# A recommendation tower on one NeuronCore: another order of the engines' chunk work, and the widening as 64-row matmuls

## The chip, the cores and the metric

One core of one Trainium2 chip. The metric is the device time of one execution in microseconds; lower is better.

## What is computed

For each of 512 examples, 26 embedding rows of 64 floats are gathered and go, with 256 dense features, through an interaction stage and three top layers. Everything is float32.

```python
x = layer_norm(dense_t @ Wd.T, gd, bd)                       # [512, 128]
y = layer_norm(einsum('bnd,ed->bne', sparse_t, Ws), gs, bs)  # 26 rows of 64 -> 128
y = einsum('bne,pn->bep', y, Wsi)                            # 26 rows -> 32 tokens
y = swapaxes(layer_norm(y, gsi, bsi), 1, 2)
T = concatenate([x[:, None, :], y], axis=1)                  # 33 tokens of 128
Z = einsum('bnd,bmd->bnm', T, T)                             # Gram matrix
out = layer_norm(Z[:, TRIL_I, TRIL_J] @ Wl.T, gl, bl)        # 528 -> 512, 384 used
h = concatenate([out[:, :384] (rest 0), dense_t], axis=1)
h = relu(h @ W_top1 + b_top1); h = relu(h @ W_top2 + b_top2); y = h @ W_top3
```

## The kernel before

The batch is 4 tiles of 128 examples; a tile is 4 chunks of 32 examples (16 in each half of the tile). The 26 x 32 rows of a chunk lie in row groups of 128: chunk m=0 of a tile brings 4 groups (PAIRS), the others 3, each for two halves. Because LayerNorm's deviation of a row is a quadratic form of it, rows are scaled first and widened from 64 to 128 last. A chunk passes through these steps, each tied to the one before by a semaphore:

1. GpSimd (POOL) gathers 128 rows with one indirect DMA (L288), two per group: 104 in all, in order of chunks. From tile 1 on, the gathers of chunk (t, m) wait for mix_done of chunk (t-1, min(m+1, 3)).
2. TensorE (PE) turns the groups (transpose_rows, L356) into the bank p_rt, and ScalarE (ACT) moves them to rows_t (rows_out, L553).
3. PE multiplies by quad into p_q (quad_rows, L364). VectorE (DVE) makes the product with rows and its sum (L838, L841), ACT the root (row_root, L564), DVE its inverse and the scaled rows (L843, L845).
4. PE mixes the 26 rows to 32 tokens (mix_tables, L372) in p_mix; rows 0 to 63 of the result are the first half's, 64 to 127 the second half's. ACT moves each half in a 64-row copy to mix (mix_move, L558), which has a 65th row for the bias.
5. PE widens each half with one 65-row, 512-column matmul (widen, L382) into p_y, which has two banks, one for each half. ACT squares (square, L585), DVE sums (token_variance, L851), ACT takes the root (token_root, L590), DVE inverts (L857) and writes the tokens tok (make_tokens, L862). p_y is free for the next chunk when tok is made.
6. PE makes 32 small products (token_products, L393), 32 output columns each, so that four lie side by side in the array; ACT moves them (gram_move, L570).

After the last chunk of a tile come the tops: DVE reorders the Gram matrices (features and pair_features, L871 to L883), PE turns them (turn_features, L405 to L409), ACT moves them (features_out, L629), PE multiplies in four blocks of ten loads (interact, L420 and L422), ACT moves and squares (interactions_out, L635), then come top1 (L437), sum_squares and feature_variance (L887, L430), feature_root (L642), invert_deviation (L892), first_layer (L900, L903), relu1, top2 (L447), relu2, top3 (L456) and outputs.

A float32 matmul shows as two LDWEIGHTS and two MATMUL records. There is no planner: every engine runs a list written by hand, a function step(t, m) for each engine, and takes it strictly in that order. In the kernel before, step(t, m) on PE turns the rows of chunk (t, m), mixes the chunk one before, makes quad for (t, m), makes the token products of the chunk three before, and widens the chunk one before. On ACT, step moves the rows of (t, m), takes the token root of the chunk two before, moves the mix of the one before, takes the row root of (t, m), moves the Grams of the one three before and squares the one before. On DVE it makes the tokens of the chunk two before, scales the rows of (t, m), and sums the squares of the one before. The tops of a tile are spread over the next two tiles. Tiles 2 and 3 run in a loop (Fori), on each of PE, ACT and DVE. Setup work (dense_share, top_bias, turn_bias, extra_weights on PE; dense_move, bias_move, scale_top, add_bias, scale_pairs, centre_extra on ACT; dense_token, pair_sums, extra_sums on DVE) stands between the steps of tiles 0 and 1. After the loop each engine has a written tail, L518 on for PE.

Of the kernel before, what the change touches and what calls it, by code (L numbers as in the profile page):

```python
# [9 lines left out]
E = 128  # L10
# [50 lines left out]
def dlrm_tower(nc, table, ids, first, setup_a, setup_b, w_pairs, w_dense_token, w_top1, w_top1_dense, w_top2,  # L61
# [6 lines left out]
    with ctx:  # L68
# [22 lines left out]
        eps = part(F, f_at, 1)  # L91

# [6 lines left out]
        bs_row = part(A, a_at, E)[D_SP:D_SP + 1, :]  # L99
# [17 lines left out]
        ws_g = sb("ws_g", [D_SP + 1, E])  # L117
# [29 lines left out]
        mix = sb("mix", [D_SP + 1, 2, EX, PROJ])  # L147
# [30 lines left out]
        def sems(*names):  # L178
# [10 lines left out]
        wsi_ready, wsc_ready, quad_ready, wd_ready, proj_ready, bs_ready, select_ready, x_ready = sems(  # L189
            "wsi_ready", "wsc_ready", "quad_ready", "wd_ready", "proj_ready", "bs_ready", "select_ready", "x_ready")  # L190
# [11 lines left out]
        y_done, y_squared, y_red, y_rooted, y_inverted, tok_made, x_put, gram_done, gram_out = sems(  # L202
            "y_done", "y_squared", "y_red", "y_rooted", "y_inverted", "tok_made", "x_put", "gram_done", "gram_out")
# [18 lines left out]
        def back(t, m, k):  # L222
            return (t, m - k) if k <= m else (t - 1, m - k + CHUNKS)

        def real(t, m=0):

            return not isinstance(t, int) or 0 <= t < TILES
# [5 lines left out]
        def free_after(eng, sem, count):  # L233

            if not isinstance(count, int) or count > 0:
                eng.wait_ge(sem, count)

        def places(t):


            last = isinstance(t, int) and t == TILES - 1
            return (p_mix, p_rt, zc_last, h1_last) if last else (p_a, p_b, zc_loop, h1_loop)
# [52 lines left out]
        def _(pe):  # L295
# [6 lines left out]
            pe.matmul(p_q[D_SP:D_SP + 1, 0:PROJ], ones[0:N_SP, 0:1], wsi_c[:, :], start=True, stop=True)\  # L302
                .then_inc(col_sums, 1)
# [93 lines left out]
            def turn_features(t):  # L397
# [3 lines left out]
                if isinstance(t, int) and t == 0:  # L401
                    pe.wait_ge(wf_ready, 1)
# [4 lines left out]
                pe.matmul(to_b[0:1, 0:P], ones[:, 0:1], xt[:, bass.ds(t * P, P)], start=True, stop=True)  # L407
# [4 lines left out]
            def interact(t, blocks=range(4)):  # L412
# [3 lines left out]
                if isinstance(t, int) and t == 0:  # L416
# [42 lines left out]
            def step(t, m):  # L459
                before, third = back(t, m, 1), back(t, m, 3)  # L460
                if real(t):
                    transpose_rows(t, m)
                if m == 0 and isinstance(t, int) and t == 0:
                    dense_share(2)
                if real(*before):
                    mix_tables(*before)
                if m == 1 and real(t - 2):
                    feature_variance(t - 2)
                if m == 0 and real(t - 2):
                    interact(t - 2, [1, 2, 3])  # L470
                if m == 2 and real(t - 2):
                    top2(t - 2)
                if real(t):
                    quad_rows(t, m)
                if real(*third):
                    token_products(*third)
                if m == 3 and real(t - 1):
                    turn_features(t - 1)
                if m == 1 and real(t - 2):
                    top1(t - 2)  # L480
                if m == 2 and real(t - 2):
# [560 lines left out]
```

## Time and profile before

| what | value |
|---|---|
| median of 3 runs | 178.45 us (178.1 to 180.64) |
| span of the profiled execution | 177.5 us |
| its own time | not listed apart from the three runs; the median is 0.95 us over the span |
| instructions | 4366 |
| granted TensorE clock, mean | 0.952 |
| busy: PE, DVE, ACT, POOL | 153.7, 118.7, 89.9, 101.1 us |

The span runs from the first to the last instruction of one execution. PEld is the load of weights, which runs beside PE. A timeline row gives the start in us from the span's start, the duration, the engine and the line; a bracket says how long the engine was idle before it and what released it. A row that merges several instructions says x4.

### The profile page before, as it was taken

Reading aid. Unit: us, or ns where it says so; the run is one execution under the profiler, and the core shown is the slowest. Engines: PE = TensorE matmul, PEld = TensorE weight load, DVE = VectorE, ACT = ScalarE, POOL = GpSimd, SP = SyncE. Lnnn points to the kernel's source line nnn. Section 1 sums busy time; section 2 is a strip of 40 time slices with the busy share of each in tenths; the row PEclk is TensorE's granted clock in tenths of the full one; section 3 lists DMA queues with packets and bytes.
Section 4 is the critical chain, followed back from the end, with each engine's and each line's share of the span. In section 5 each row is a group of like instructions: output and inputs, shape, how many; then the busy total and the mean of one; then the engine's idle time right before and its main releaser. Section 6 shows DMA issues by size and latency. Waiting matters only on the chain.

```text
span 177.5 us, 4366 instructions
## 1 busy us (share of the span) xinstructions
PE 153.7 (87%) x1798; PEld 114.6 (65%) x1798; DVE 118.7 (67%) x224; ACT 89.9 (51%) x201; POOL 101.1 (57%) x109
## 2 busy tenths in 40 slices
PE   2499796889699958875999999999999997989984
PEld 2244360758183655745979787696978764879972
DVE  2289896456858768933248889865888986675250
ACT  3014254555554758592256467655556766333242
POOL 3777777777777777777777777777774000000000
PEclk9999999686999969995699999999999999999999
DMA  5994601011111111111111110111111000000000
GB/s 107 382 350 140 213 17 30 22 33 22 30 28 30 29 29 29 26 25 26 33 23 33 22 33 22 33 25 29 29 23 22 0 0 4 0 4 0 0 4 0
DMA packets 5265, 8.46 MB, mean 48 GB/s; under 512 B 1889, under 2 KB 2273, under 8 KB 5122
## 3 DMA queue, kind: packets, MB, share of 16 engines
q0 software_dynamic: 3328, 3.41, 9.1%
q1 hardware_dynamic: 1922, 4.83, 7.9%
q8 instruction: 11, 0.18, 0.4%
q14 instruction: 4, 0.03, 0.1%
HBM read 8.23 MB, written 0.00 MB: 46 GB/s over the span
## 4 chain that ended last, share of the span: by engine, by line
POOL 33%; PE 28%; DVE 16%; issue 14%; ACT 5%; DMA 2%; DVEq 0%; ACTq 0%
POOL rows L288 33%; PE p_a L420 5%; PE p_y L382 3%; PE p_b L447 3%; PE p_mix L372 3%; DVE y_var L851 3%; PE p_q L364 2%; DVE tok L862 2%; DVE q_var L841 2%; PE p_mix L420 2%; DVE prod L838 2%; DVE z_sum L887 2%; PE p_g L393 2%; PE p_a L437 2%; DMA rows<-in_table,idx 1%
## 5 line engine op out<-in xcount | busy, mean ns | idle before, releaser
L288 POOL DMA_INDIRECT rows<-in_table,idx x104 | 100.5, 966 | 31.7 <-issue 31.4
L382 PE MATMUL p_y<-mix,ws_g 65*128 65x512 f32 x64 | 31.9, 622 | 0.9 <-DVE tok L862 0.9
L372 PE MATMUL p_mix<-proj,rows 128*128 128x192 f32 (+4 forms) x128 | 23.8, 336 | 0.0
L851 DVE TENSOR_REDUCE y_var<-sq 128x16 f32<-128x512 f32 x32 | 20.4, 675 | 3.8 <-ACT sq L585 3.8
L558 ACT ACTIVATE mix<-p_mix 64x512 f32<-64x512 f32 x32 | 18.8, 588 | 7.1 <-PE p_mix L372 6.6
L372 PEld LDWEIGHTS p_mix<-proj,rows 128*128 128x128 f32 x128 | 22.2, 217 | 0.1
L862 DVE TENSOR_TENSOR tok<-p_y,y_inv 128x512 f32<-128x512 f32 x32 | 20.6, 685 | 1.1
L356 PEld LDWEIGHTS p_rt<-setup_a_sb,rows 128*128 128x128 f32 x52 | 6.5, 151 | 21.1 <-issue 11.0
L356 PE MATMUL p_rt<-setup_a_sb,rows 128*128 128x128 f32 x52 | 9.5, 299 | 12.0 <-DMA rows<-in_table,idx 12.0
L585 ACT ACTIVATE sq<-p_y 128x512 f32<-128x512 f32 x32 | 17.8, 589 | 1.9 <-PE p_y L382 1.9
L382 PEld LDWEIGHTS p_y<-mix,ws_g 65*128 65x128 f32 x64 | 11.2, 196 | 10.2 <-issue 7.9
L553 ACT ACTIVATE rows_t<-p_rt 128x384 f32<-128x384 f32 (+1 forms) x16 | 8.2, 514 | 15.1 <-PE p_rt L356 15.0
L364 PE MATMUL p_q<-quad,rows_t 128*128 128x128 f32 x104 | 15.8, 294 | 0.0
L838 DVE TENSOR_TENSOR prod<-p_q,rows 128x384 f32<-128x384 f32 (+1 forms) x16 | 9.3, 578 | 9.4 <-PE p_q L364 9.1
L364 PEld LDWEIGHTS p_q<-quad,rows_t 128*128 128x128 f32 x104 | 14.4, 210 | 0.5 <-issue 0.5
L857 DVE RECIPROCAL y_inv<-y_std 128x32 f32<-128x32 f32 x16 | 5.6, 352 | 13.2 <-ACT y_std L590 13.2
L420 PEld LDWEIGHTS p_a<-zt,wp 128*128 128x128 f32 x96 | 13.0, 207 | 1.8 <-issue 1.7
L420 PE MATMUL p_a<-zt,wp 128*128 128x128 f32 x96 | 14.0, 292 | 0.0
L393 PE MATMUL p_g<-tok 128*32 128x34 f32 x1024 | 13.5, 199 | 0.4 <-DVE tok L862 0.3
L393 PEld LDWEIGHTS p_g<-tok 128*32 128x32 f32 x1024 | 11.1, 109 | 3.5 <-issue 1.2
L564 ACT ACTIVATE q_std<-q_var,first_sb 128x6 f32<-128x6 f32 (+1 forms) x16 | 4.8, 299 | 16.4 <-DVE q_var L841 16.4
L570 ACT ACTIVATE grams<-p_g 128x272 f32<-128x272 f32 x16 | 10.2, 636 | 2.8 <-PE p_g L393 2.6
(142 smaller groups left out, 212.8 us busy)
## 6 DMA issues: line engine op xcount, KB each, us to landing
rows<-in_table,idx POOLq DMA_INDIRECT x104, 2.4
w<-in_w_top SPq DMA_DIRECT2D x5, 256.0 KB, 3.4
wp<-in_w_pairs SPq DMA_DIRECT2D x1, 1024.0 KB, 9.1
dn<-in_dense SPq DMA_DIRECT2D x1, 512.0 KB, 4.9
w_d<-in_w_top_dense SPq DMA_DIRECT2D x1, 512.0 KB, 6.8
setup_a_sb<-in_setup_a SPq DMA_DIRECT2D x1, 503.0 KB, 5.8
setup_b_sb<-in_setup_b SPq DMA_DIRECT2D x1, 479.0 KB, 7.6
first_sb<-in_first SPq DMA_DIRECT2D x1, 144.5 KB, 2.2
```

Of the source, the lines that this page charges most:

```text
L288: pool.indirect_dma_start(out=rows[:, g, half, :], out_offset=None, in_=table, in_offset=bass.IndirectOffsetOnAxis(ap=idx[:, t, c:c + 1], ...
L356: mm = pe.transpose(p_rt[:, i * P:(i + 1) * P], rows[:, g, :, :].rearrange("p h d -> p (h d)"), ident)
L364: mm = pe.matmul(p_q[:, i * P:(i + 1) * P], rows_t[:, i, :], quad[:, :], start=True, stop=True)
L372: mm = pe.matmul(p_mix[:, lo:hi], rows[:, g, :, :].rearrange("p h d -> p (h d)"), proj[:, g, j0:j1, :], start=(i == 0), stop=(i == len(NEE ...
L382: pe.matmul(p_y[:, half * COLS:(half + 1) * COLS], ws_g[:, :], mix[:, half, :, :].rearrange("p b q -> p (b q)"), start=True, stop=True)\
L393: mm = pe.matmul(p_g[32 * j:32 * j + 32, s * GRAM:(s + 1) * GRAM], tok[:, m % 2, b, 2:GRAM], tok[:, m % 2, b, :], start=True, stop=True)
L420: pe.matmul(to[:, o * P:(o + 1) * P], wp[:, c, o * P:(o + 1) * P], zt[:, c, :], start=(c == 0), stop=False)
L558: act.activation(mix[0:D_SP, half, :, :].rearrange("p b q -> p (b q)"), p_mix[half * D_SP:(half + 1) * D_SP, :], ACT.Copy).then_inc(mix_ou ...
L585: act.activation(sq[:, half * COLS:(half + 1) * COLS], p_y[:, half * COLS:(half + 1) * COLS], ACT.Square, scale=float(PROJ) ** -0.5).then_ ...
L838: dve.tensor_tensor(prod[:, 0:k, :, :], p_q[:, 0:k * P].rearrange("p (g h d) -> p g h d", h=2, d=D_SP), here, ALU.mult).then_inc(prod_done, 1)
L851: dve.tensor_reduce(y_var[:, half * EX:(half + 1) * EX], sq[:, half * COLS:(half + 1) * COLS].rearrange("p (b q) -> p b q", q=PROJ), AX.X, ...
L862: dve.tensor_tensor(tok[:, m % 2, b, 2:GRAM], p_y[:, half * COLS:(half + 1) * COLS].rearrange("p (b q) -> p b q", q=PROJ), y_inv[:, b].uns ...
```

## The change

The widening changes: mix becomes one tile of 128 rows, moved with one 128-row copy, and ws_g holds the weights twice, in rows 0 to 63 and 64 to 127. Each half is then multiplied with 64 rows of the array, in two pieces of 256 columns, in the order piece 0 half 0, piece 0 half 1, piece 1 half 0, piece 1 half 1. The bias no longer comes from a 65th row: ACT writes it into both banks of p_y ahead of the matmuls (seed_tokens), which add to it (start=False).

The order changes on every engine: mix, widening and squares of chunk (t, m) are in its own step, the token products, token root, tokens and Gram move of a chunk come one step later, and the tops of a tile lie in the next tile, with top2, relu2, top3 and outputs in the first step of the one after it. The tables' gathers and what they wait for stay as they are. The loop over tiles 2 and 3 is written out, and the setup work is put in other places between the steps. Cut to its core:

```diff
-        ws_g = sb("ws_g", [D_SP + 1, E])
+        ws_g = sb("ws_g", [P, E])
+        seed = sb("seed", [P, PROJ])
...
-        mix = sb("mix", [D_SP + 1, 2, EX, PROJ])
+        mix = sb("mix", [P, COLS])
...
             def widen(t, m):
 
-                for half in range(2):
-                    pe.wait_ge(mix_out, 2 * n(t, m) - 1 + half)
-                    free_after(pe, tok_made, 2 * n(t, m) - 3 + half)
-                    pe.matmul(p_y[:, half * COLS:(half + 1) * COLS], ws_g[:, :],
-                              mix[:, half, :, :].rearrange("p b q -> p (b q)"), start=True, stop=True)\
-                        .then_inc(y_done, 1)
+                pe.wait_ge(mix_out, n(t, m))
+                for piece in range(2):
+                    for half in range(2):
+                        if piece == 0:
+                            pe.wait_ge(y_seeded, 2 * n(t, m) - 1 + half)
+                        d, lo = slice(half * D_SP, (half + 1) * D_SP), piece * COLS // 2
+                        mm = pe.matmul(p_y[:, half * COLS + lo:half * COLS + lo + COLS // 2], ws_g[d, :],
+                                       mix[d, lo:lo + COLS // 2], start=False, stop=True, skip_group_check=True)
+                        if piece == 1:
+                            mm.then_inc(y_done, 1)
...
             def step(t, m):
-                before, third = back(t, m, 1), back(t, m, 3)
...
+                u = t - 1
+                transpose_rows(t, m)
+                if t == 0 and m == 0:
                     dense_share(2)
+                if m == 1 and real(u):
+                    turn_features(u)
+                if m == 2 and real(u):
+                    interact(u, [2])
+                if m == 3 and real(u):
+                    feature_variance(u)
+                quad_rows(t, m)
+                if m == 0 and real(u - 1):
+                    top2(u - 1)
+                if m == 1 and real(u):
+                    interact(u, [0, 1])
+                if m == 2 and real(u):
+                    interact(u, [3])
+                if m == 3 and real(u):
+                    top1(u, [0, 1, 2])
+                mix_tables(t, m)
+                if m == 3 and real(u):
+                    top1(u, [3])
+                if real(*before(t, m)):
+                    token_products(*before(t, m))
+                if m == 0 and real(u - 1):
+                    top3(u - 1)
+                widen(t, m)
...
             dense_share(1)
             step(0, 0)
             dense_share(3)
-            pe.wait_ge(dense_out, 2)
-            step(0, 1)
             top_bias()
             pe.wait_ge(proj_ready, 2)
+            step(0, 1)
+            turn_bias()
             step(0, 2)
-            turn_bias()
+            extra_weights([0, 1])
             step(0, 3)
-            extra_weights([0, 1])
+            extra_weights([2, 3])
             step(1, 0)
-            extra_weights([2, 3])
+            pe.wait_ge(x_ready, TILES)
...
-            with pe.Fori(2, TILES) as t:
+            for t in range(2, TILES):
                 for m in range(CHUNKS):
                     step(t, m)
...
             token_products(t, 3)
-            interact(u, [3])
-            top1(u, [0, 1])
+            top2(u)
             turn_features(t)
-            feature_variance(u)
-            top1(u, [2, 3])
+            top3(u)
             interact(t)
...
             def mix_move(t, m):
                 act.wait_ge(mix_done, n(t, m))
+                act.activation(mix[:, :], p_mix[:, :], ACT.Copy).then_inc(mix_out, 1)
+
+            def seed_tokens(t, m):
+
+                if t == 0 and m == 0:
+                    act.wait_ge(seed_ready, 1)
                 for half in range(2):
-                    act.activation(mix[0:D_SP, half, :, :].rearrange("p b q -> p (b q)"),
-                                   p_mix[half * D_SP:(half + 1) * D_SP, :], ACT.Copy).then_inc(mix_out, 1)
+                    free_after(act, tok_made, 2 * n(t, m) - 3 + half)
+                    act.activation(p_y[:, half * COLS:(half + 1) * COLS].rearrange("p (b q) -> p b q", q=PROJ),
+                                   seed[:, :].unsqueeze(1).broadcast_to([P, EX, PROJ]), ACT.Copy).then_inc(y_seeded, 1)
...
+            def step(t, m, between=None):
+
+                u = t - 1
+                rows_out(t, m)
+                if t == 0 and m == 0:
                     dense_move(2)
...
+                if m == 1 and real(u):
+                    features_out(u)
+                if m == 3 and real(u):
+                    feature_root(u)
+                if real(*before(t, m)):
+                    token_root(*before(t, m))
+                put_dense_token(t, m)
+                row_root(t, m)
+                if m == 2 and real(u):
+                    interactions_out(u)
+                if m == 0 and real(u - 1):
+                    relu2(u - 1)
+                seed_tokens(t, m)
+                mix_move(t, m)
+                if real(*before(t, m)):
+                    gram_move(*before(t, m))
+                if m == 0 and real(u - 1):
+                    outputs(u - 1)
+                square(t, m)
+                if m == 3 and real(u):
+                    relu1(u)
                 if between:
                     between()
...
+            step(0, 0, lambda: dense_move(3))
             bias_move()
...
+            step(0, 1, lambda: [scale_top(0), scale_top(1)])
+            step(0, 2, lambda: [scale_top(2), add_bias(0), add_bias(1)])
+            step(0, 3, lambda: [add_bias(2), add_bias(3)])
+            step(1, 0, lambda: [centre_extra(), scale_pairs(0), scale_pairs(1), scale_pairs(2), scale_pairs(3)])
...
-            for half in range(2):
-                i = dve.tensor_copy(mix[D_SP:D_SP + 1, half, :, :],
-                                    p_q[D_SP:D_SP + 1, 0:PROJ].unsqueeze(1).broadcast_to([1, EX, PROJ]))
-            i.then_inc(bs_ready, 1)
+            dve.tensor_scalar(seed[:, :], p_q[:, 0:PROJ], bs, None, ALU.mult).then_inc(seed_ready, 1)
...
             def step(t, m, between=None):
 
-                before, second = (back(t, m, k) for k in (1, 2))
...
+                u, prior = t - 1, before(t, m)
+                if real(*prior):
+                    token_variance(*prior)
+                row_variance(t, m)
+                if real(*prior):
+                    invert_token_deviation(*prior)
+                scale_rows(t, m)
+                if real(*prior):
+                    make_tokens(*prior)
+                if m == 0 and real(u):
+                    features(u)
+                    pair_features(u)
+                if m == 2 and real(u):
+                    sum_squares(u)
+                if m == 3 and real(u):
+                    invert_deviation(u)
+                    first_layer(u)
                 if between:
                     between()
```

In the tails, PE, ACT and DVE have only the token products, root and tokens of the last chunk, top2, top3 and outputs of tile 2, and the tops of tile 3.

## Rows read from the trace of the kernel before

**Rows 1.** Page, part 1 and part 2: busy time, and 40 slices of the span (tenths).
```profile
PE 153.7 (87%) x1798; PEld 114.6 (65%) x1798; DVE 118.7 (67%) x224; ACT 89.9 (51%) x201; POOL 101.1 (57%) x109
...
PE   2499796889699958875999999999999997989984
...
PEclk9999999686999969995699999999999999999999
```

**Rows 2.** Groups by line and shape: the gathers (busy us, mean ns, idle before).
```profile
L288 POOL DMA_INDIRECT rows<-in_table,idx x104 | 100.5, 966 | 31.7 <-issue 31.4 <-POOL idx L275 0.3
```

**Rows 3.** Timeline (start us, us, engine, line): one chunk of three row groups.
```profile
104.53 0.75 PEld L364 LDWEIGHTS p_q<-quad,rows_t 128*128 128x128 f32 x6
...
105.51 0.56 DVE L838 TENSOR_TENSOR prod<-p_q,rows 128x384 f32<-128x384 f32 x1
...
106.49 1.98 PE L382 MATMUL p_y<-mix,ws_g 65*128 65x512 f32 x4
...
106.69 0.30 ACT L564 ACTIVATE q_std<-q_var,first_sb 128x6 f32<-128x6 f32 x1 [1.23 <-DVE q_var L841]
...
107.25 0.56 DVE L845 TENSOR_TENSOR rows<-rows,q_inv 128x384 f32<-128x384 f32 x1
...
107.66 0.59 ACT L585 ACTIVATE sq<-p_y 128x512 f32<-128x512 f32 x1
...
108.51 0.60 ACT L585 ACTIVATE sq<-p_y 128x512 f32<-128x512 f32 x1 [0.26 <-PE p_y L382]
...
108.64 1.26 PE L372 MATMUL p_mix<-proj,rows 128*128 128x96 f32 x8
```

**Rows 4.** Timeline: one chunk of four row groups.
```profile
89.36 0.97 PEld L364 LDWEIGHTS p_q<-quad,rows_t 128*128 128x128 f32 x8
...
92.58 0.69 DVE L845 TENSOR_TENSOR rows<-rows,q_inv 128x512 f32<-128x512 f32 x1
```

**Rows 5.** Groups by line and shape: pieces of a chunk on ACT, DVE and PE.
```profile
L553 ACT ACTIVATE rows_t<-p_rt 128x384 f32<-128x384 f32 x12 | 5.8, 486 | 9.3 <-PE p_rt L356 9.3
...
L862 DVE TENSOR_TENSOR tok<-p_y,y_inv 128x512 f32<-128x512 f32 x32 | 20.6, 685 | 1.1
...
L558 ACT ACTIVATE mix<-p_mix 64x512 f32<-64x512 f32 x32 | 18.8, 588 | 7.1 <-PE p_mix L372 6.6
...
L637 ACT ACTIVATE z_sq<-zc 128x512 f32<-128x512 f32 x3 | 1.9, 632 | 0.1
...
L393 PE MATMUL p_g<-tok 128*32 128x34 f32 x1024 | 13.5, 199 | 0.4 <-DVE tok L862 0.3
```

**Rows 6.** Groups by line and shape: setup work on ACT.
```profile
L607 ACT ACTIVATE wp<-wp,small 128x512 f32<-128x512 f32 x4 | 3.2, 788 | 0.0
...
L618 ACT ACTIVATE h_dense<-h_dense,bias 128x512 f32<-128x512 f32 x4 | 2.7, 698 | 0.0
```

**Rows 7.** Timeline: first chunk scaled, bias product, and one load at half clock.
```profile
21.69 0.69 DVE L845 TENSOR_TENSOR rows<-rows,q_inv 128x512 f32<-128x512 f32 x1
...
26.75 2.73 PE L341 MATMUL p_b<-w,setup_b_sb 128*1 128x512 f32 x6
...
33.20 1.40 PEld L364 LDWEIGHTS p_q<-quad,rows_t 128*128 128x128 f32 x6
```

**Rows 8.** Timeline: from the last Gram move to the last interactions.
```profile
155.18 0.64 ACT L570 ACTIVATE grams<-p_g 128x272 f32<-128x272 f32 x1 [2.57 <-PE p_g L393]
...
155.86 1.31 DVE L871 STREAM_TRANSPOSE zb<-grams 128x1088 f32<-128x1088 f32 x1 [1.54 <-ACT grams L570]
...
157.67 0.62 DVE L883 COPY zp<-zb 128x512 f32<-128x512 f32 x1
...
158.47 0.11 PEld L405 LDWEIGHTS p_rt<-setup_a_sb,zb 128*66 128x66 f32 x1
...
161.04 0.97 PEld L420 LDWEIGHTS p_mix<-zt,wp 128*128 128x128 f32 x8
...
165.82 0.60 ACT L635 ACTIVATE zc_last<-p_mix 128x512 f32<-128x512 f32 x1 [1.92 <-PE p_mix L422]
```

More of the change, by code:

```diff
@@ L91, in dlrm_tower @@
         eps = part(F, f_at, 1)
+        bs = part(F, f_at, 1)
         ident = part(A, a_at, P)
@@ L212, in dlrm_tower, with before @@
         block = ctx.enter_context(nc.Block())
-        def back(t, m, k):
-            return (t, m - k) if k <= m else (t - 1, m - k + CHUNKS)
+        def before(t, m):
+            return (t, m - 1) if m else (t - 1, CHUNKS - 1)
         def real(t, m=0):
-            return not isinstance(t, int) or 0 <= t < TILES
+            return t >= 0
         def n(t, m=0):
@@ L459, in step @@
             def step(t, m):
-                before, third = back(t, m, 1), back(t, m, 3)
-                if real(t):
-                    transpose_rows(t, m)
-                if m == 0 and isinstance(t, int) and t == 0:
+                u = t - 1
+                transpose_rows(t, m)
+                if t == 0 and m == 0:
                     dense_share(2)
[L465 to L481, printed above, removed]
-                    top3(t - 2)
-                if real(*before):
-                    widen(*before)
-                if m == 3 and real(t - 1):
-                    interact(t - 1, [0])
+                if m == 1 and real(u):
[21 more added lines that the diff above has]
+                widen(t, m)
             dense_share(0)
@@ L688, in step @@
                 if between:
                     between()
-                if real(*before):
-                    put_dense_token(*before)
-                    square(*before)
-                if m == 1 and real(t - 2):
-                    relu1(t - 2)
             dense_move(0)
             dense_move(1)
-            step(0, 0)
-            step(0, 1, lambda: dense_move(3))
+            step(0, 0, lambda: dense_move(3))
             bias_move()
-            step(0, 2, lambda: scale_top(0), lambda: scale_top(1))
@@ L702, in _ @@
-            step(0, 3, lambda: scale_top(2), lambda: add_bias(0))
-            step(1, 0, lambda: add_bias(1))
-            step(1, 1, lambda: scale_pairs(0), lambda: scale_pairs(1))
-            step(1, 2, centre_extra, lambda: scale_pairs(2))
-            step(1, 3, lambda: scale_pairs(3), lambda: [add_bias(2), add_bias(3)])
-            with act.Fori(2, TILES) as t:
+            step(0, 1, lambda: [scale_top(0), scale_top(1)])
+            step(0, 2, lambda: [scale_top(2), add_bias(0), add_bias(1)])
@@ L708, in _ @@
+            step(0, 3, lambda: [add_bias(2), add_bias(3)])
+            step(1, 0, lambda: [centre_extra(), scale_pairs(0), scale_pairs(1), scale_pairs(2), scale_pairs(3)])
+            for m in range(1, CHUNKS):
+                step(1, m)
+            for t in range(2, TILES):
                 for m in range(CHUNKS):
```

142 lines of the change are left out of this document (39 added, 103 removed).

## The prediction

> **What bounds the kernel now.** Three views, in this order. First the page's busy shares and slices: PE is busy for 87% of the span and nearly solid from the middle on [rows 1]. Then the group of the gathers: 104 of them at 966 ns with 31.4 us of issue between, so (100.5 + 31.4)/104 = 1.27 us each and 26 x 1.27 = 33 us for a tile [rows 2]. So two things pace the kernel: the stream of gathers in the first half, PE in the second. No wait inside a chunk does: the timeline of a chunk shows DVE, ACT and PE each taking up work of another chunk while one is between steps, which is what products three chunks late and widening one chunk late buy. Last the timelines themselves, for the length of each link of a chunk [rows 3 to 5]: they matter because the new order closes these links into one ring.
>
> **The ring.** In the new order PE can't turn chunk m+1 into quad before rows_out(m+1); ACT does that after square(m); that needs widen(m), mix_move(m), mix_tables(m), the scaled rows of m, and so quad(m). No work of another chunk can loosen this, whatever PE has free. I add it up for three groups, from the start of rows_out, R, to that of the next.
> - R to scaled rows, S: the move 0.49 [rows 5]; from the first load of quad at 104.53 to scaled rows at 107.25 + 0.56 = 107.81 is 3.28 [rows 3]; a link 0.03. S = R + 3.80. Token variance and token inverse of the chunk before lie in gaps of DVE.
> - S to widening. PE mixes for 1.26 [rows 3], but ACT's list has the two seeds ahead of mix_move, and seed 1 waits for the tokens of the chunk before, which DVE makes after S: 2 x 0.685 = 1.37 less overlap, 1.32 [rows 5]. Then a seed, which no row shows. Bounds: 0.49 (a move of 384 columns) and 0.79 (an ACT pass with scale and bias) [rows 5, 6]; I take 0.63, the 512-column pass that reads SBUF [rows 5]. Then mix_move: 128 x 512 in one pass, 0.60 as the like move at 165.82 [rows 8]. With links 0.10: 2.65. So the widening starts at S + 2.65; the mix (1.3) and the token products (0.8 to 1.0) fit beside it.
> - Widening and squares. Today the first square starts 107.66 - 106.49 = 1.17 after the start and the second 2.02 after it [rows 3], for 2 x 2 passes of 512 columns at some 0.43. The new form has eight passes of 256, 0.21 each. Its concurrency isn't in the trace; the nearest row is the token products, four column groups side by side: 13.5 us for 1024 records of 34 columns, 13 ns each [rows 5]. A pass of 512 at 0.43 makes 34 columns 29 ns, so these overlap more than twofold. With the two passes of one matmul in the same rows and passes starting in order, only neighbours of different halves overlap: five slots of 0.21 for eight passes. Then half 0 is ready 1.17 after the start, half 1 at 1.4, and the squares (0.59 each [rows 3]) end at 2.3. Fully side by side would give about the same end, since ACT squares in sequence; one after the other (half 1 at 2.02, squares one behind the other) ends at 2.8. I take 2.3.
> - One ring: 3.80 + 2.65 + 2.30 = 8.75 us. With four groups the first part is 0.60 + 0.03 + (92.58 + 0.69 - 89.36 = 3.91) = 4.54 [rows 4], so 9.5. A tile is 3 x 8.75 + 9.5 = 35.75 us, over the 33 of the gathers, before any top is in it.
>
> The Trainium skill, TensorE: Matmul & The Clock Gate, section Part 3: Packing small matmuls — row/col tiling, says that matmuls in different row groups run side by side, starting a few ns apart. By it half 1 would be ready with half 0, at 1.2, and the ring would be shorter by at most 0.1. TensorEngine Tiling (Array Packing) of the Trainium skill, section Key Properties, says that a change of tiling mode drains the array; the 64-row widening adds two such changes per chunk. Today's passage from column-tiled products to the widening shows no gap over 0.1 us, and 32 x 0.1 = 3 us would come on top if each cost that.
>
> **What the tops add to the ring**, per tile from tile 1 on:
> - m=1: turn_features(u) stands between transposes and quad, and needs DVE's reordering, which waits for the Gram move. That move starts at S + 2.62, after mix_move, and zb is made 158.29 - 155.18 = 3.1 later [rows 8]: S + 5.75, with S of step m=0. The ring is then at R = S + 4.95 and wants quad at R + 0.5. Turning takes 1.2, so quad waits until S + 7.0: 1.5 lost, with links 1.6.
> - m=2: interact block [2] (ten loads; four blocks take 165.82 - 161.04 = 4.78, so 1.2 [rows 8]) before quad: transposes (0.6) and it outlast squares and rows_out by 0.25. The blocks behind quad (2.3) lie beside DVE's 2.30 and cost nothing.
> - m=3: top1 [3] after the mix pushes the products and the widening by 0.3; relu1 after the squares is 0.63 (as the pass above). m=0: top3 ahead of the widening, 0.15.
> Together 2.95, so 38.7 us per tile.
>
> **Sum.**
> - Scaled rows of (0,0) at 21.69 + 0.69 = 22.4 [rows 7], as before: the seed copy replaces three small copies of DVE, which waited for nothing on this path. Without tokens to wait for: mix 1.3, move 0.6, links 0.1, widening and squares 2.3: 26.7.
> - Then dense_share(3) (as four passes of the widening, 2.0), its move 0.6, top_bias 2.73 [rows 7], which waits for that move, and transposes 0.6, less the 1.0 by which PE is ahead of ACT: R(0,1) = 31.7. Before, only the gathers (eight, then six) set this.
> - (0,1) to (0,3): 3 x 8.75, and behind the squares on ACT, in front of the next rows_out: two scale_top 1.4; one and two add_bias 2.1 (0.70 each [rows 6]); in the third PE's extra_weights [2, 3] with transposes, 2.3. R(1,0) = 31.7 + 26.25 + 5.8 = 63.8.
> - (1,0): 9.5, then centre_extra, which waits for the Gram features and extra_sums (1.8 past the squares), 0.7, and four scale_pairs 3.2 [rows 6]: 5.7. R(1,1) = 79.0; turn_features lies inside this.
> - (1,1) to (1,3): 26.25 + 0.25 + 0.3 + 0.63 = 27.4: R(2,0) = 106.4. Tiles 2 and 3: 77.4, to 183.8. The gathers are no longer late: those of tile 2 start when mix(1,1) is done, some 84, and its first eight take 10 us.
> - Tail from the last squares at 183.2: sum 0.69, root 0.3, inverse 0.35, tokens 1.3, products 0.8, so the Gram move starts at 186.7. From there today's tail is 177.5 - 155.18 = 22.3 [rows 8], less 0.4 for tile 2's top1 ahead of the interactions: 21.9. End 208.6.
>
> The unrolled loop I put at nothing: a loop's turn shows as no wait of its own in the timelines. The saved mix copy (two of 588 ns become one [rows 5]) and the shorter widening are in the ring, already counted; the two seeds make up for them.
>
> **The clock.** The PEclk slices fall to 5 and 6 right after slices in which PE is busy 5 to 6 tenths [rows 1]: that is the 1.2 GHz level for part of a slice, against 2.4. Then loads take double: six of quad 1.40 against 0.75 [rows 3, 7]. The ring leaves PE idle for 2.3 us between quad and mix in each chunk without tops (tile 0, (1,0)), before and after turn_features, and 3.9 us ahead of the last tokens. A wholly slow chunk would lose 0.7 at quad, 0.6 at the mix past its slack, 1.0 at the widening: 2.3. I take six places at about 0.9: 5.5. Bounds: 0 and 16 x 2.3 + 5 = 42. So the span is 214.1, and with the 0.95 outside it, as in the median of the runs, 215 us.
>
> The Trainium skill, TensorE: Matmul & The Clock Gate, section Part 1: The HAM clock gate, holds that the slow clock is the default and activity releases it. The slices agree, 5 after a 5; by that rule a PE that idles more lies slow more often, and the sum would be nearer to the second rival's 232 than to 215.
>
> **Rivals.**
> - The halves run one after the other: eight passes are 1.7 and the ring is 0.5 longer, 16 x 0.5 = 8: 223. For it: nothing in this trace shows 64-row work side by side. Against: the column groups do overlap.
> - The clock stays low through most of tiles 0 and 1 and parts of the rest: ten slow chunks at 2.3, 23 in place of 5.5: 232. For it the slices; against it, slices at 6 tenths with a full clock next to them, and gaps filled by tops in tiles 2 and 3.
> - The other side: the ring closes within the gathers' 1.27 x 6 = 7.6 us, because seeds and squares are far cheaper than the rows say. Then the gathers set all: last rows at 3.4 + 104 x 1.27 + 2 = 137, a last chunk of 8.7, a tail of 25.4: 171 + 1 = 172, faster by 4%. The point is a ring under 7.6; the rows give 8.75, and even with the seeds at nothing (mix 1.3, move 0.6) it is 8.0. Against it also the setup in front of (0,1), which no short ring gives back.
> - The change doesn't do what it says: products one late but the ring open, because ACT's squares end before the widening matters. Then 185 to 190. The lists exclude it.
>
> **How the numbers follow.** Forecast 0.58; serial halves 0.18; slow clock 0.17; the other side 0.04, of which half ends within 2% because the ring closes only near 7.6; open ring 0.03. The forecast's own range is 207 to 220 (clock 0 to 9, seeds 0.49 to 0.79). Taking in serial halves and most of the slow clock gives 205 to 231. Faster or slower by 2% is about what a measurement can tell here: faster 0.02, same 0.02, slower 0.96.
>
> **What would show it.** PE's busy share near 65%; a step of 8.7 to 9.5 us in tiles 2 and 3, with L845 as the wait before the mix; mix_move right behind a seed, that behind tok; the first square 1.2 after the widening's start, not 1.7; rows_out of (0,1) near 32, of (2,0) near 106; POOL waiting long for mixes. It is wrong if steps are shorter than 8, if quad of the next chunk runs before squares, or if seeds take over 0.8.

## The result: 212.6 us against 178.9, and the profile after

The changed kernel takes 212.64 us (median of 4 runs, 212.29 to 212.79) beside 178.91 us for the kernel before. The ratio is 1.186, 95% interval 1.179 to 1.193. Its profiled execution has a span of 210.2 us. The forecast was 215 us, with 205 to 231.

The page of the changed kernel: its busy shares, and the slices of PE, of POOL and of TensorE's granted clock.

```profile
span 210.2 us, 4393 instructions
...
PE 155.8 (74%) x1862; PEld 120.3 (57%) x1862; DVE 116.8 (56%) x222; ACT 99.8 (47%) x217; POOL 102.0 (49%) x109
...
PE   2797587648859383997786799777779977569855
...
POOL 4777877577717750067777727777771000000000
...
PEclk9999769995878967699999999999999999958997
...
PE 51%; DVE 21%; ACT 20%; issue 4%; DMA 2%; SPq 1%; ACTq 0%
```

The slices of POOL and the chain that ended last, in the kernel before:

```profile
POOL 3777777777777777777777777777774000000000
...
POOL 33%; PE 28%; DVE 16%; issue 14%; ACT 5%; DMA 2%; DVEq 0%; ACTq 0%
```

Before, the slices of PE were nearly solid from the middle on [rows 1], and POOL never rested until it was through. Now PE is 74% busy instead of 87%, with about the same work in it, and POOL has stretches of nothing: the gathers wait for the kernel, no longer the kernel for the gathers. The last line of each listing is the chain that ended last, by engine. The gathers were a third of it; now PE, DVE and ACT hand over to each other along it, and POOL is not in it. That is what a ring of dependent steps looks like.

The timeline of one chunk of the changed kernel (tile 2, m=2) shows the ring in full:

```profile
129.15 0.50 ACT L544 ACTIVATE rows_t<-p_rt 128x384 f32<-128x384 f32 x1
...
129.70 0.94 PE L363 MATMUL p_q<-quad,rows_t 128*128 128x128 f32 x6
...
130.67 0.56 DVE L815 TENSOR_TENSOR prod<-p_q,rows 128x384 f32<-128x384 f32 x1 [0.58 <-PE p_q L363]
...
132.41 0.56 DVE L827 TENSOR_TENSOR rows<-rows,q_inv 128x384 f32<-128x384 f32 x1
...
132.88 1.28 DVE L846 TENSOR_TENSOR tok<-p_y,y_inv 128x512 f32<-128x512 f32 x2
...
133.02 1.36 PE L371 MATMUL p_mix<-proj,rows 128*128 128x96 f32 x8 [1.27 <-DVE rows L827]
...
133.60 1.20 ACT L556 ACTIVATE p_y<-seed 128x512 f32<-128x512 f32 x2 [0.30 <-DVE tok L846]
...
134.73 0.58 ACT L548 ACTIVATE mix<-p_mix 128x512 f32<-128x512 f32 x1
...
135.37 1.13 PE L384 MATMUL p_y<-mix,ws_g 64*128 64x256 f32 x8 [0.29 <-issue]
...
136.53 1.09 ACT L582 ACTIVATE sq<-p_y 128x512 f32<-128x512 f32 x2 [0.69 <-PE p_y L384]
...
137.50 0.50 ACT L544 ACTIVATE rows_t<-p_rt 128x384 f32<-128x384 f32 x1
...
138.05 0.94 PE L363 MATMUL p_q<-quad,rows_t 128*128 128x128 f32 x6 [0.85 <-ACT rows_t L544]
```

Each row starts within about 0.1 us of the end of the one that it needs, or of the one ahead of it in its list, through three engines. (Between prod and rows lie its sum, the root and the inverse, which are left out here.) The mix copy stands behind two seeds, which stand behind the tokens. From rows_out to rows_out it is 137.50 - 129.15 = 8.35 us. Each of the three engines is idle for part of it, waiting for another.

Where the 34 us arise, by the starts of rows_out in both kernels (us from the span's start):

| rows_out of | before | after | forecast |
|---|---|---|---|
| (0,1) | 23.1 | 34.5 | 31.7 |
| (1,0) | 49.7 | 68.4 | 63.8 |
| (1,1) | 57.8 | 82.8 | 79.0 |
| (2,0) | 83.0 | 110.3 | 106.4 |
| (3,0) | 116.0 | 146.7 | 145.1 |
| (3,3) | 139.8 | 173.9 | 174.1 |
| end of the span | 177.5 | 210.2 | 214.1 |

The forecast's starts are those of its sum at full clock; only its last row has the 5.5 us for the slow clock in it. Some 11 us are lost ahead of (0,1), 25 by (1,1), 34 by the last chunk. The tail behind it, which holds less of tile 2's tops than before, is 36.3 us against 37.7: 1.4 us come back.

The granted clock by stretches of the changed kernel. A row has the stretch and its length, then busy us and number of instructions of PE, PEld, DVE, ACT and POOL; the column after POOL's is the clock (1.00 is 2.4 GHz), then come the share of the DMA engines and GB/s:

```profile
22.00:34.00 12.00, 10.04 (x27) 4.55 (x28) 3.68 (x4) 2.85 (x6) 9.52 (x9) 0.72 0.14 25
...
45.00:57.00 12.00, 8.66 (x94) 5.83 (x92) 5.26 (x11) 6.17 (x13) 8.80 (x10) 0.72 0.14 26
...
68.00:83.00 15.00, 7.76 (x101) 5.46 (x99) 8.02 (x14) 8.29 (x16) 7.34 (x8) 0.83 0.11 20
...
110.00:146.00 36.00, 29.32 (x452) 24.83 (x452) 23.89 (x44) 20.95 (x49) 24.67 (x26) 1.00 0.14 26
...
183.00:210.00 27.00, 18.54 (x177) 16.20 (x177) 7.95 (x11) 5.85 (x15) 0.00 (x0) 0.81 0.00 1
```

Tile 2 runs at full clock throughout. The stretches of tiles 0 and 1 and of the tail lie at the 1.2 GHz level for a good part. In tile 0 and (1,0) PE sits idle for 2.39 to 2.80 us ahead of each mix, in tile 2 for 1.27 or less.

### The profile page after: what moved, and what is told of

Same layout as the page of the kernel before. It is cut to its first block, busy times and chain, and to the rows that moved or that the text cites. A ratio compares the mean times of both kernels' runs of the same rounds, so it can differ in the third digit from the quotient of the medians.

```text
span 210.2 us, 4393 instructions
## 1 busy us (share of the span) xinstructions
PE 155.8 (74%) x1862; PEld 120.3 (57%) x1862; DVE 116.8 (56%) x222; ACT 99.8 (47%) x217; POOL 102.0 (49%) x109
## 3 DMA queue, kind: packets, MB, share of 16 engines
q0 software_dynamic: 3328, 3.41, 8.8%
## 4 chain that ended last, share of the span: by engine, by line
PE 51%; DVE 21%; ACT 20%; issue 4%; DMA 2%; SPq 1%; ACTq 0%
PE p_mix L371 8%; PE p_q L363 7%; PE p_y L384 7%; PE p_g L396 5%; DVE prod L815 4%; DVE q_var L818 4%; ACT sq L582 4%; DVE rows L827 3%; ACT p_y L556 3%; PE p_a L423 3%; DMA dn<-in_dense 2%; ACT q_std L562 2%; ACT rows_t L544 2%; DVE tok L846 2%; DVE zb L855 2%
## 5 line engine op out<-in xcount | busy, mean ns | idle before, releaser
L371 PEld LDWEIGHTS p_mix<-proj,rows 128*128 128x128 f32 x128 | 21.0, 206 | 22.2 <-DVE rows L827 22.2
L556 ACT ACTIVATE p_y<-seed 128x512 f32<-128x512 f32 x32 | 19.1, 600 | 17.4 <-DVE tok L846 17.4
L384 PE MATMUL p_y<-mix,ws_g 64*128 64x256 f32 x128 | 21.6, 460 | 2.2 <-ACT mix L548 1.9
L363 PEld LDWEIGHTS p_q<-quad,rows_t 128*128 128x128 f32 x104 | 13.5, 199 | 14.1 <-ACT rows_t L544 13.3
L384 PEld LDWEIGHTS p_y<-mix,ws_g 64*128 64x128 f32 x128 | 13.1, 217 | 5.1 <-ACT mix L548 3.3
L396 PEld LDWEIGHTS p_g<-tok 128*32 128x32 f32 x1024 | 12.1, 120 | 6.4 <-DVE tok L846 4.5
L423 PE MATMUL p_a<-zt,wp 128*128 128x128 f32 x96 | 14.3, 298 | 0.4 <-ACT zt L627 0.4
L548 ACT ACTIVATE mix<-p_mix 128x512 f32<-128x512 f32 x16 | 9.3, 584 | 3.8 <-PE p_mix L371 3.8
L827 DVE TENSOR_TENSOR rows<-rows,q_inv 128x384 f32<-128x384 f32 (+1 forms) x16 | 9.5, 592 | 0.5
L818 DVE TENSOR_REDUCE q_var<-prod 128x6 f32<-128x384 f32 (+1 forms) x16 | 9.4, 586 | 0.6
```

The source lines that it names most:

```text
L363: mm = pe.matmul(p_q[:, i * P:(i + 1) * P], rows_t[:, i, :], quad[:, :], start=True, stop=True)
L371: mm = pe.matmul(p_mix[:, lo:hi], rows[:, g, :, :].rearrange("p h d -> p (h d)"), proj[:, g, j0:j1, :], start=(i == 0), stop=(i == len(NEE ...
L384: mm = pe.matmul(p_y[:, half * COLS + lo:half * COLS + lo + COLS // 2], ws_g[d, :], mix[d, lo:lo + COLS // 2], start=False, stop=True, ski ...
L396: mm = pe.matmul(p_g[32 * j:32 * j + 32, s * GRAM:(s + 1) * GRAM], tok[:, m % 2, b, 2:GRAM], tok[:, m % 2, b, :], start=True, stop=True)
L423: pe.matmul(to[:, o * P:(o + 1) * P], wp[:, c, o * P:(o + 1) * P], zt[:, c, :], start=(c == 0), stop=False)
L556: act.activation(p_y[:, half * COLS:(half + 1) * COLS].rearrange("p (b q) -> p b q", q=PROJ), seed[:, :].unsqueeze(1).broadcast_to([P, EX, ...
```

## Experiments

Ten kernels, each timed beside the kernel before, which took 179.1 to 179.5 us. "Changed order" means here all that differs from before but the widening: the lists, the places of the setup work, the tails and the loop that is written out.

**The widening alone, and the order alone.** The first has the lists of before and the new widening, the second the new lists and the old widening.

```diff
 (old step on ACT, e1)
                 if real(*before):
                     mix_move(*before)
+                    seed_tokens(*before)
 (new step on ACT, e2)
-                seed_tokens(t, m)
                 mix_move(t, m)        # two 64-row copies again
```

> The kernel before with the new widening alone: the old lists, one 128-row copy of the mix, two seeds, four 64-row matmuls. My theory (the new order, not the widening, costs the 34 us): the old lists leave no ring, so the 16 chunks save some 0.9 us of TensorE each only where TensorE is what is late; the gathers still land at about 137 us, so 175 to 180 us, the same as before within 2%. Rival (the seeds and the change of row grouping cost the time): the seeds add 0.6 us per chunk on ScalarE and 16 chunks come out 10 to 30 us longer, 190 to 205 us.

Measured 180.15 us, ratio 1.003 (0.998 to 1.007). The new widening with its seeds costs nothing measurable and brings nothing in the old order, and the rival is out.

> The changed kernel with the 65-row widening of the kernel before: two 64-row copies of the mix, no seeds, two matmuls of 512 columns. My theory: the ring stays closed; from scaled rows to the start of the widening it is about as long, the second square starts 2.0 us after the widening's start instead of 1.2 + 0.6, so the ring is 0.3 to 0.5 us longer and the kernel takes 217 to 221 us. Rival (the new widening is what slows the changed kernel): back to 180 to 195 us.

Measured 223.99 us, ratio 1.246 (1.235 to 1.257): 3 us over my range. Tile 2 takes 157.56 - 119.94 = 37.6 us there, by rows_out, against 146.73 - 110.32 = 36.4: 0.3 per chunk, as expected. The rest came ahead of tile 2: rows_out of (2,0) is at 119.9 instead of 110.3, with a mean granted clock of 0.864 instead of 0.911. So the whole slowdown belongs to the order, and the new widening softened it by 11 us.

**Do the two halves of the array work side by side?** One kernel swaps the loops over half and piece, one puts both halves on rows 0 to 63.

```diff
-                for piece in range(2):
-                    for half in range(2):
+                for half in range(2):          # e3
+                    for piece in range(2):
...
-                        d, lo = slice(half * D_SP, (half + 1) * D_SP), piece * COLS // 2
+                        d, lo = slice(0, D_SP), piece * COLS // 2        # e9, order as changed
```

> The changed kernel with the four 64-row matmuls in the order half 0 piece 0, half 0 piece 1, half 1 piece 0, half 1 piece 1. My model (two passes of a matmul in the same rows and passes starting in order, so only neighbours of different halves overlap): seven slots of 0.21 instead of five, half 1 ready 0.4 us later, the ring 0.2 to 0.3 longer, 3 to 5 us more: 215 to 218 us. If the array ran whichever half is free, no difference: 212 to 213. If nothing overlaps in the changed kernel, no difference either, and the first square starts at 1.2 us in both.

Measured 212.30 us, and the widening still takes 1.14 us. My picture, in which only neighbours in the list overlap, is wrong. The eight matmul records of this widening start in pairs, at 134.8, 135.1, 135.3 and 135.5 us, as those of the changed kernel do, while passes in one half start 0.21 apart (e9 below). The matmul of half 1 that stands third in this list thus starts beside the first, ahead of the one that stands second.

> The changed kernel with all four 64-row matmuls taking rows 0 to 63 of the array (both halves get the first half's mix, so half of the tokens are computed from other data). The order of the halves made no difference in the run before, which contradicts my picture of neighbours overlapping. If the shorter widening comes from two row groups working side by side, all eight passes now queue in one group: the widening takes 1.9 us instead of 1.14, the ring 0.5 to 0.8 more, 220 to 225 us. If a 64-row float32 pass simply takes half as long per column as a 65- or 128-row one (0.107 us for 256 columns), nothing changes: the widening 1.14 us, 211 to 213.5 us.

Measured 228.73 us, 3.7 over my range. The widening of the two kernels, e3 first and e9 behind it, each at full clock there:

```profile
134.77 1.14 PE L384 MATMUL p_y<-mix,ws_g 64*128 64x256 f32 x8 [0.29 <-ACT mix L548]
```

```profile
153.10 1.99 PE L384 MATMUL p_y<-mix,ws_g 64*128 64x256 f32 x8
```

The same eight passes take 1.99 us in one row group and 1.14 in two. The difference, 0.85, is four passes of 0.21: half of the passes lie fully beside the others, in either order. The ring pays less than that, since the squares follow one another anyway: from rows_out of (2,2) to that of (2,3) it is 155.67 - 146.68 = 8.99 us in e9, 0.64 more than 8.35. So 16 x 0.64 = 10 of the 16 us over the changed kernel are the ring. The rest goes with a lower clock, 0.843 to 0.879 in its runs against 0.895 to 0.911; nothing here takes it apart further. The Trainium skill, TensorE: Matmul & The Clock Gate, section Part 3: Packing small matmuls — row/col tiling, says that matmuls in different row groups run side by side. These two runs agree, with 1.14 against 1.99.

**The seeds.**

```diff
-                seed_tokens(t, m)
                 mix_move(t, m)
...
-                                       mix[d, lo:lo + COLS // 2], start=False, stop=True, skip_group_check=True)
+                                       mix[d, lo:lo + COLS // 2], start=True, stop=True, skip_group_check=True)
```

> The changed kernel without the seeds: the matmuls overwrite p_y, so the bias of the widened rows is left out of the computation. The 32 seeds are 19.1 us of ScalarE's busy time and stand behind the tokens and ahead of the mix copy. My theory: without them the widening waits for the token products instead (ready 0.1 us before), so the ring is 0.1 to 0.2 us shorter and the kernel takes 209 to 211.5 us. Rival (the seeds are on the path at full price, 0.6 to 1.2 us a chunk): 193 to 203 us.

Measured 213.22 us, ratio 1.184 (1.172 to 1.196): no gain, and 1.7 over my range. In tile 2 the ring is 0.12 shorter per chunk on average (147.76 - 111.83 = 35.9 us for the tile), as expected, and 0.30 in (2,2), the chunk shown above (8.05 against 8.35). By the start of tile 2 that kernel was later than the changed one by 1.5 us, with a clock of 0.883 on the whole, which my range had left out. So 19 us of busy time on ACT are worth some 16 x 0.12 = 2 us on the ring, for the mix and the token products fill nearly the same wait. The lower clock goes with the rest: its one run at 0.906 took 210.98 us, inside my range.

**The clock.** Matmuls of 128 x 512 that nobody reads, in PE's idle stretches.

```diff
                 if m == 1 and real(u):
+                    if t == 1:
+                        busy(p_mix, 2)
                     turn_features(u)
+                    if t == 1:
+                        busy(p_mix, 2)
...
                 quad_rows(t, m)
+                if CHUNKS * t + m <= CHUNKS:
+                    busy(p_mix, 2)
...
+            busy(p_mix, 4)             # ahead of the last token_products
+            busy(p_b, 2)               # ahead of the last top2
```

> The changed kernel with matmuls that nobody reads (128 x 512, about 0.9 us each at full clock) in TensorE's idle stretches: two behind quad in each chunk of tile 0 and in (1,0), two before and two behind turn_features in (1,1), four ahead of the last token products, two ahead of the last top2. They cost nothing if they fit the idle time. My theory: the slow clock in tiles 0 and 1 and in the tail costs some 8 to 11 us over the warm ring; with the idle time filled the mean granted clock rises from 0.91 to 0.96 or more and the kernel takes 202 to 207 us. Rival (the slow clock isn't set by TensorE's own idle time, or lies off the path): 211 to 216 us, for the dummies then only add.

Measured 201.76 us, ratio 1.128 (1.122 to 1.134), 11 us less than the changed kernel with more work in it. Its clock slices, and two of the stretches above:

```profile
PEclk9999999999999999999999999999999999999999
```

```profile
22.00:34.00 12.00, 9.72 (x39) 4.67 (x39) 4.52 (x7) 3.92 (x9) 9.26 (x10) 1.00 0.13 25
...
45.00:57.00 12.00, 10.07 (x167) 6.49 (x168) 7.08 (x15) 7.75 (x16) 7.90 (x9) 1.00 0.13 27
```

The clock never fell, and the span is 199.9 us; the time is 0.2 under my range. So the slow clock costs at least 210.2 - 199.9 = 10.3 us of span, and what PE does in its idle time decides whether it falls. By the starts of rows_out, 3.2 us of it arise ahead of (0,1) (31.4 against 34.5), 6.6 by (1,1), 8.2 by (2,0), and the last 2.1 in the tail; tile 2 takes 36.4 us in both kernels.

**The setup.**

```diff
-            step(0, 0)
-            dense_share(3)
-            top_bias()
-            step(0, 1)
-            turn_bias()
-            step(0, 2)
-            extra_weights([0, 1])
-            step(0, 3)
-            extra_weights([2, 3])
-            step(1, 0)
+            step(0, 0, lambda: dense_share(3))       # behind quad_rows
+            step(0, 1, top_bias)
+            step(0, 2, turn_bias)
+            step(0, 3, lambda: extra_weights([0, 1]))
+            step(1, 0, lambda: extra_weights([2, 3]))
```

On ACT, dense_move(3), scale_top and add_bias go behind row_root (add_bias(3) into (1,2)), and scale_pairs(2) and (3) ahead of the row_root of (1,1).

> The changed kernel with the setup work moved from between the steps into the ring's own gaps: dense_share(3), top_bias, turn_bias and extra_weights on TensorE behind quad, where it waits 2.3 us for the scaled rows; dense_move(3), scale_top, add_bias on ScalarE behind the row root; two of the four scale_pairs into (1,1). Nothing is left out. My theory: the terms 5.0 (setup ahead of (0,1)), 5.8 (extras of tile 0) and 5.7 ((1,0)) of my sum were on the path: 12 to 17 us fall away and the clock holds better: 195 to 200 us. Rival (tile 0 is set by the gathers' pace, so the setup hides there anyway): 208 to 212 us.

Measured 197.60 us, ratio 1.104 (1.096 to 1.112): 15 us less, with nothing left out. All of it arises in tile 0: the mix copy of (1,0) starts at 59.3 instead of 74.7. The 5.7 us that I had put behind (1,0) did not come back, for from that mix copy to the next it is 15.2 us in both kernels. So the 15 us are the 10.8 of my sum ahead of (1,0) and more; a part is the clock's, whose mean rose from 0.911 to 0.948, and no run here separates the two. In the gap behind quad, setup work costs little; between two steps it was on the path.

**The ring cut at rows_out.**

```diff
 (PE, behind quad_rows and the tops)
+                if after(t, m)[0] < TILES:
+                    transpose_rows(*after(t, m))
                 mix_tables(t, m)
 (ACT)
                 row_root(t, m)
+                if after(t, m)[0] < TILES:
+                    rows_out(*after(t, m))
```

> The changed kernel with transpose_rows and rows_out of the next chunk done inside the present one (TensorE behind quad, ScalarE behind the row root), so quad of the next chunk no longer waits for the squares. This cuts the ring at the link that I named. A second ring remains by my count: squares, token variance, row variance of the next chunk on VectorE in that order, row root, scaled rows, tokens, seed, mix copy, widening: 2.9 + 1.1 + 0.4 + 0.2 + 0.6 + 1.3 + 0.6 + 0.6 = 7.8 with links, against 8.35 measured. So 0.6 per chunk and relu1's 0.6 per tile: 201 to 206 us. If the link rows_out behind squares were the only one that closes the ring, the ring would fall to about 6.8 and the kernel would take 190 to 195 us. If the ring is closed elsewhere: 210 to 213 us.

At the head of a step both stay for (0,0) alone. Measured 198.34 us, ratio 1.110 (1.103 to 1.118): 2.7 us below my range. It is the answer with a second ring, not that with 6.8. Two squares of tile 2 and what lies between them:

```profile
116.52 1.08 ACT L587 ACTIVATE sq<-p_y 128x512 f32<-128x512 f32 x2 [0.33 <-PE p_y L387]
...
124.37 1.09 ACT L587 ACTIVATE sq<-p_y 128x512 f32<-128x512 f32 x2 [0.63 <-PE p_y L387]
```

```profile
124.48 0.75 PEld L366 LDWEIGHTS p_q<-quad,rows_t 128*128 128x128 f32 x6
...
125.00 1.28 DVE L840 TENSOR_REDUCE y_var<-sq 128x16 f32<-128x512 f32 x2 [2.00 <-ACT sq L587]
...
126.19 0.55 DVE L822 TENSOR_TENSOR prod<-p_q,rows 128x384 f32<-128x384 f32 x1
```

quad now starts beside the squares, as it should, but prod waits behind y_var on DVE, and the ring is 7.85 us, where I had counted 7.8. What I missed lies in tile 0: mix_move of (1,0) is at 66.4 instead of 74.7. The likely reason is that rows_out taken ahead also no longer stands behind ACT's setup passes; that isn't shown by itself.

**Both, and with the old widening.** Gaps and rows ahead together, and six unread matmuls in the tail.

> The changed kernel with the rows of the next chunk ahead, the setup in the gaps, and six unread matmuls in TensorE's two idle stretches of the tail. By my account the three causes are mostly separate: 212.6, less 15 (setup), less about 8 (ring 7.8 in place of 8.35 in the chunks of tiles 2 and 3 and half of tile 1, and relu1), less 2 (slow clock in the tail): 186 to 191 us. It stays above the kernel before, whose gathers set the pace at 1.25 us each, 32.5 a tile, for a tile of the new order is still 34.4. Rival (the rows ahead already hid the setup, so the gains don't add): 193 to 197 us.

Measured 194.12 us, ratio 1.081 (1.072 to 1.091). The rival was right and my sum was wrong. Rows of that kernel in tile 0:

```profile
31.32 0.55 PE L358 MATMUL p_rt<-setup_a_sb,rows 128*128 128x128 f32 x3 [1.05 <-DMA rows<-in_table,idx]
...
38.77 0.90 PE L358 MATMUL p_rt<-setup_a_sb,rows 128*128 128x128 f32 x3 [0.88 <-DMA rows<-in_table,idx]
...
49.09 0.66 PE L358 MATMUL p_rt<-setup_a_sb,rows 128*128 128x128 f32 x4 [2.38 <-DMA rows<-in_table,idx]
```

The rows of the next chunk are turned ahead of the mix of this one, and in tile 0 they now wait for the gathers, and so does the mix behind them in the list. rows_out starts at 23.1 for (0,1), 49.8 for (1,0) and 58.6 for (1,1), against 23.1, 49.7 and 57.8 in the kernel before: tile 0 has the gathers' pace again. Both edits gained in tile 0, 15.4 and 8.3 us at the mix copy of (1,0), and the two together gain 13.4.

> The same, but with the 65-row widening of the kernel before (two 64-row copies, no seeds). In the ring that is left, the seeds stand between the tokens and the mix copy; without them the widening starts some 0.5 us earlier, and its second half ends 0.4 later. My theory: within 3 us of the run with the 64-row widening, 186 to 193 us; the 11 us by which the old widening lost in the changed kernel came from a clock that fell more often and 0.3 us of ring per chunk. Rival (the 64-row widening is worth its 11 us in any order): 197 to 202 us.

Measured 193.86 us, ratio 1.079 (1.071 to 1.086), 0.3 us from the run with the new widening and 0.9 over the range that I gave. The 11 us between the two widenings in the changed order are gone here.

No version comes near the kernel before. The best of the new order are 8% over it. Half of what is left arises in one step. In the kernel with both edits (e8), the mix copy of (1,0) is 2.4 us later than before, that of (1,1) 10.7 and the last 16.0. Rows of that step:

```profile
61.28 0.58 ACT L557 ACTIVATE mix<-p_mix 128x512 f32<-128x512 f32 x1
...
66.66 0.39 PE L411 MATMUL p_b<-setup_a_sb,zb 128*66 128x128 f32 x1 [3.61 <-ACT wf L607]
...
71.32 2.05 PE L426 MATMUL p_a<-zt,wp 128*128 128x128 f32 x8 [1.42 <-ACT wp L613]
...
77.72 0.59 ACT L557 ACTIVATE mix<-p_mix 128x512 f32<-128x512 f32 x1
```

PE waits for ACT's setup of wf and wp, the weights of the interactions, ahead of turn_features and of the interactions of tile 0, which its list has ahead of the mix, and from 61 to 78 us its granted clock is 0.70. The same stretch takes 15.2 us in the changed kernel and 8.2 before. No run here moves these tops away.

## Why the prediction was right, and which of its terms were not

- **The mechanism held.** The new lists close a ring, and the ring's tile (36.4 us measured) is longer than the gathers' (33). e1 and e2 show that the changed order, not the widening, costs the time. e7 shows that the named link, quad behind rows_out behind the squares, closes the ring: with that link opened it falls to the next one, 7.85.
- **The length of the ring was 0.4 too high.** From rows_out to scaled rows 3.80 was forecast and 132.97 - 129.15 = 3.82 measured. From there to the widening 2.65 was forecast and 135.37 - 132.97 = 2.40 measured: the tokens end 1.19 after the scaled rows instead of 1.32, and the mix copy starts inside the second seed's row, so the links that I added were not there. Widening and squares, 2.30 forecast, 137.50 - 135.37 = 2.13 measured.
- **The halves.** The first square was forecast at 1.17 after the start and came at 136.53 - 135.37 = 1.16. The working for it was wrong: I allowed overlap only between neighbours, while e3 and e9 show both halves fully side by side. The two squares in sequence hide the difference, as the text said. The rival of serial halves is out; e9 shows its price, 0.85 in the widening and 0.64 on the ring, where 0.5 was forecast. The change of tiling, for which the prediction held up to 3 us possible, shows no price on the ring: the widening starts 0.06 us after the mix copy's end.
- **The tops.** 2.95 per tile forecast. Of a tile's 36.4 us, 3 x 8.35 + 9.1 = 34.15 are the ring (9.1 is an estimate: the first part of (2,0) takes 4.55 instead of 3.82), so they add some 2.2. (The wait for turn_features, 1.6 forecast: prod starts 122.31 - 119.55 = 2.76 after rows_out where the free ring has 130.67 - 129.15 = 1.52, so 1.2.)
- **The clock was under-sized.** 5.5 us was forecast, 10.3 measured by e5; the second rival's 23 was further off. It is the term that hid the others: the sum at full clock was 208.6 and e5 gives 199.9, 8.7 lower, of which the shorter ring is 15 x 0.4 = 6 and the tops about 2. The two errors had opposite signs, so it is partly luck that 215 came so close to 212.6. The reading of the clock slices [rows 1] was also loose. Of the six slices below 9 only two, the 8th and the 20th, follow a slice with PE at 5 or 6; the 5 stands in one slice with PE's 5, not after it, and the 10th, a 6, follows two slices with PE at 8.
- **Outside the span** 0.95 us was forecast, the median less the span of one execution. The changed kernel's profiled execution took 212.29 us for a span of 210.2, so it is 2.1.
- **The setup** was forecast at 5.0, 5.8 and 5.7 on the path, 16.5 together. At full clock its places come out about right: rows_out of (0,1) is at 31.4 in e5, where 31.7 was forecast, and (1,0) to (1,1) takes 14.3, where 15.2 was. e6 took 15 us away ahead of (1,0), a part of it through the clock, and nothing behind it. In the changed kernel rows_out of (0,1) came 2.8 late, since mix, widening and share in front of it ran at the slow clock: the share took 3.41 us for four passes instead of 1.88.
- **One sign missed.** PE's busy share was to be near 65% and is 74%. Of the 155.8 us some 15 come from passes at the slow clock: without its unread matmuls (18.8 us) e5 has 159.8 - 18.8 = 141.0, which is 67% of 210.2.
- **Still open**: the unrolled loop was put at nothing, and no run tests it by itself; the rows of (2,2) above leave no time for it in the ring. Nor was it tried to shorten the second ring, with y_var ahead of prod on DVE.

The rows of the slow clock in the changed kernel, for the mix, the widening and the dense share behind (0,0) and for the last top2:

```profile
22.58 1.89 PE L371 MATMUL p_mix<-proj,rows 128*128 128x160 f32 x8 [2.80 <-DVE rows L827]
...
25.16 2.08 PE L384 MATMUL p_y<-mix,ws_g 64*128 64x256 f32 x8 [0.69 <-ACT mix L548]
...
27.17 3.41 PE L321 MATMUL p_b<-dn,w_d 128*128 128x512 f32 x4
```

```profile
203.65 3.35 PE L450 MATMUL p_rt<-h_last,w 128*128 128x128 f32 x16 [2.23 <-ACT h_last L644]
```

The first mix and the last top2 stand behind idle stretches of 2.80 and 2.23 us; the widening and the share follow at the same level. Each takes 1.4 to 1.8 times its time at full clock (1.36, 1.13, 1.88 and 2.05 us).

## What to carry to other kernels

When lists in strict order are rewritten, follow one chunk from an instruction back to the same instruction of the next chunk, through every list. If each step on that way waits for the one before, the sum of their durations is the time per chunk, whatever the busy shares say. In such a ring, busy time is worth what its place is worth: 19 us of seeds some 2, setup between the steps about its length. Two edits that gain in the same stretch don't add once another pace, here the gathers, is next.

## What the runs showed of the hardware

- PE's idle stretches of 2.4 to 2.8 us per chunk cost more through the clock than they look: parts of tiles 0 and 1 and of the tail ran at the 1.2 GHz level, which made the span 10.3 us longer. Ten unread matmuls in tile 0 and (1,0), four around turn_features and six in the tail kept it at 2.4 GHz and made the kernel 11 us faster.
- Two 64-row float32 matmuls in different halves of the array's rows run fully side by side, whichever order the list has them in: 1.14 us for eight passes of 256 columns, 1.99 in one half. With half 0's two matmuls listed ahead of half 1's, the records still start in pairs.
- Seeding PSUM, the memory that matmuls write, from ScalarE costs 0.60 us for 128 x 512, as a move out of PSUM does (0.58 to 0.60).
